# Attention over eight groups on one core: a shorter inverse square root, row maxima negated at once, and half of the query weights split one step later

## The chip, the cores and the metric

The kernel runs on one core of one Trainium2 chip. The metric is the device time of one execution in microseconds (us). Before the change three runs took 988.73, 989.47 and 993.34 us, so the median is 989.47 us.

## What is computed

Two layers act on x, 512 tokens (two batches of 256) of width 512. Each layer is a cross-attention block and a feed-forward block, each with a layer norm in front and a residual sum behind. The change touches only the third block, the layer norms and the norms of keys and queries:

```python
x = x + _L0_xattn_ref(_layernorm(x), ctx_4096, ...)        # one quantised matmul
x = x + _L0_ffn_ref(_layernorm(x), ...)                    # gated FFN, NF4 weights
x = x + _L1_xattn_ref(_layernorm(x), ctx_4096, ...)        # attention, below
x = x + _L1_ffn_ref(_layernorm(x), ...)                    # 16 experts and 4 shared

def _L1_xattn_ref(latents, context, Wq, Wk, Wv, Wo, q_norm_w, k_norm_w):
    kv = jnp.concatenate([context, latents], axis=1)       # 512 + 256 keys a batch
    q = rms_norm((latents @ Wq) by 32 heads of 128, q_norm_w)
    k = rms_norm((kv @ Wk) by 8 heads, k_norm_w);  v = kv @ Wv
    probs = softmax(qg @ k.T / np.sqrt(128))               # 4 query heads share a key head
    return (probs @ v) @ Wo
```

rms_norm multiplies by rsqrt(mean(x*x) + 1e-6) and _layernorm divides by the square root of the variance plus 1e-5.

## The kernel before

The engines run five instruction streams that meet through semaphores; each stream is written out in the order in which its engine runs it, and no scheduler moves anything. In order of time the program is: the quantised matmul, the FFN (14 units in 7 pairs, `pair`, with the context's values and keys projected between them), the projections of the own tokens, the attention, and the experts.

The attention has 8 groups g (one per key head), and each group has 16 steps n, for head h = n % 4 and token tile s = n // 4 (128 tokens). A step is a score matrix of 128 queries by 768 keys:

- TensorE (PE) computes the scores (`score`, L944 and L945: 3 products of 512 and 3 of 256 columns). Two score buffers alternate, so the scores of step n + 2 need the exponentials of step n. Then it does parts of older steps: a third of the values product (`attend`), one head of the output projection (`project_out`), and a piece of the query projection of the next group (`next_queries`, matmuls on L726, for k blocks 0 to 3 of the weights, three matmuls each).
- VectorE (DVE) takes the maximum of each row (`row_maximum`, L1370) and multiplies it by minus the query's inverse norm (`negate_maximum`, L1379). ScalarE (ACT) needs that for the exponential (L659).
- ACT then writes the high half of the probabilities (L432), GpSimd (POOL) the low half (L426), and SyncE (SP) starts a DMA that transposes both.
- DVE also adds an output projection to the residual (`add_attention`, L1397), splits outputs (`out_lo`, L1389), queries (`query_lo`, L1332) and weights: `wo_lo` (L1324) and `wq_lo` (L1318).

Weights are split in two 16-bit parts. For the query weights of group g + 2, `wq_part` on ACT and `wq_lo` on DVE do k blocks 0 and 1 at step 14 and k blocks 2 and 3 at step 15 of group g. PE uses blocks 0 and 1 at step 15 and blocks 2 and 3 at steps 0 and 1 of the next group. There is one buffer for them.

The inverse norms come from `rsqrt` (L1074 to L1096), a generator: an integer seed (L1077 shifts the bits right, L1080 multiplies by -1 and adds a constant), two refinements (L1084, L1087, L1091 or L1093) and a last product (L1096), ten instructions, each waiting for the one before it. It serves the five layer norms (two of them halves of the last), the norms of the keys (`key_rms`) and of the queries (`query_rms`). In the attention, `advance(k)` puts k of its instructions between others: before this change one stands between a row maximum and its negation, and `run(norm)` finishes it. The query's result goes to rq_next, and `use_query_rms` (L1346) scales it into rq_now at steps 0 and 2.

## Time and profile before

| | |
|---|---|
| median of 3 runs | 989.47 us |
| profiled execution, its own time | 988.46 us |
| its span | 986.4 us |
| PE busy | 912.7 us (93%) |
| DVE busy | 761.8 us (77%) |
| ACT busy | 619.4 us (63%) |
| POOL busy | 213.2 us (22%) |
| granted PE clock, mean | 0.983 |

The span is what the profile shows of the execution; 2.06 us of its own time lie around it. A busy share is an average over stages with different limits, so the stages are read apart. Step 0 of the first attention group begins at about 358 us and the last group's scores end at about 793 us. The second section of the page, in 40 slices of 24.7 us each, shows PE at nine tenths or full in nearly all slices from the fourth on.

### The profile page before, as it was taken

The page shows a single profiled execution, that of the slowest core. Times are in us where ns is not written, and L with a number is a line of the kernel's source. Part 1 is how long each engine was busy: PE and PEld are TensorE (multiplying, and loading weights), DVE is VectorE, ACT ScalarE, POOL GpSimd, SP SyncE. Part 2 cuts the span into 40 slices and gives each one's busy share as a digit, 9 for nine tenths or more (in the row PEclk, how much of TensorE's full clock was granted, in tenths as well). Part 3 has the DMA queues.
Part 4 walks back from the last instruction along what each step waited for, and adds up shares of the span by engine and source line. Part 5 has one row for each costly group of instructions (what it writes and reads, how often), then busy time and mean ns, then how long its engine had stood idle before and what let it go on. Part 6 is the DMA issues. An engine that isn't in the chain of part 4 may idle for free.

```text
span 986.4 us, 14185 instructions
## 1 busy us (share of the span) xinstructions
PE 912.7 (93%) x4248; PEld 448.9 (46%) x4248; DVE 761.8 (77%) x1375; ACT 619.4 (63%) x896; POOL 213.2 (22%) x145
## 2 busy tenths in 40 slices
PE   0898989999999979999999999999998988999998
PEld 0343434444445444455555545554554434434443
DVE  6899698998767465878778786878778776767776
ACT  4674878878548566777667676767666734333331
POOL 0000000000000014444444444454545520000000
PEclk9998999999999998999999999999999998999999
DMA  7522244333201008876777767776678861222301
GB/s 290 191 83 77 71 121 128 87 104 96 74 1 64 1 17 155 171 160 131 162 145 139 156 140 160 164 160 125 127 149 163 169 193 65 96 96 96 101 26 43
DMA packets 221588, 115.86 MB, mean 117 GB/s; under 512 B 203632, under 2 KB 203632, under 8 KB 221552
## 3 DMA queue, kind: packets, MB, share of 16 engines
q1 hardware_dynamic: 221552, 115.41, 48.9%
q8 instruction: 19, 0.31, 0.1%
q14 instruction: 17, 0.14, 0.0%
HBM read 64.01 MB, written 1.05 MB: 66 GB/s over the span
## 4 chain that ended last, share of the span: by engine, by line
issue 60%; POOL 19%; PE 17%; DVE 2%; ACT 1%; DMA 0%; POOLq 0%; SPq 0%; DVEq 0%; ACTq 0%
POOL arena L426 19%; PE psum L726 17%; ACT arena L432 1%; DMA arena<-wo 0%; DVE arena L1397 0%; DVE arena L1486 0%; POOLq L425 0%; SPq L363 0%; ACT arena L659 0%; DVE arena L1324 0%; DVE arena L1126 0%; DVE row_max L1370 0%; DVE bn L1109 0%; DVE arena L1389 0%; DVE arena L1495 0%
## 5 line engine op out<-in xcount | busy, mean ns | idle before, releaser
L726 PE MATMUL psum<-arena 128*128 128x512 f16 x2640 | 601.0, 381 | 29.0 <-DVE arena L1163 7.2
L726 PEld LDWEIGHTS psum<-arena 128*128 128x128 f16 (+1 forms) x2640 | 256.0, 98 | 339.1 <-issue 40.9
L426 POOL TENSOR_TENSOR arena<-arena 128x768 f16<-128x768 f32 x128 | 211.7, 1654 | 583.8 <-ACT arena L432 583.8
L432 ACT ACTIVATE arena<-arena 128x768 f16<-128x768 f32 (+2 forms) x212 | 193.1, 925 | 94.8 <-DVE arena L1492 72.6
L659 ACT ACTIVATE arena<-psum,neg_max,rq_now 128x768 f32<-128x768 f32 x128 | 126.7, 990 | 102.6 <-DVE neg_max L1379 99.4
L1370 DVE TENSOR_REDUCE row_max<-psum 128x1 f32<-128x768 f32 x128 | 122.2, 955 | 66.4 <-PE psum L945 66.0
L1157 DVE SCALAR_TENSOR_TENSOR arena<-arena 128x768 f32<-128x768 f32 x168 | 148.6, 952 | 12.8 <-ACT arena L483 12.5
L944 PE MATMUL psum<-arena 128*128 (+1 forms) x384 | 132.4, 381 | 2.7 <-ACT arena L659 2.7
L483 ACT ACTIVATE arena<-arena,curve_b 128x1536 f32<-128x1536 int32 (+1 forms) x84 | 127.6, 1566 | 3.4 <-DVE arena L1157 2.6
L432 ACT ACTIVATE arena<-psum 128x512 f16<-128x512 f32 (+3 forms) x126 | 72.2, 586 | 79.1 <-PE psum L726 68.0
L945 PE MATMUL psum<-arena 128*128 (+1 forms) x384 | 105.0, 274 | 0.0
L1397 DVE SCALAR_TENSOR_TENSOR arena<-psum,inv_sum,arena 128x512 f32<-128x512 f32 x128 | 95.4, 745 | 5.8 <-PE psum L726 2.6
L780 PE MATMUL psum<-arena 128*128 128x512 f32 x224 | 98.4, 592 | 0.0
L787 PE MATMUL psum<-arena 128*128 128x512 f32 x112 | 58.9, 675 | 11.3 <-DVE arena L1231 11.3
L780 PEld LDWEIGHTS psum<-arena 128*128 128x128 f32 x224 | 42.6, 190 | 53.2 <-issue 52.6
L1402 DVE SCALAR_TENSOR_TENSOR arena<-arena 128x1536 f16<-128x1536 f32 x20 | 35.1, 1757 | 35.2 <-ACT arena L432 35.2
L944 PEld LDWEIGHTS psum<-arena 128*128 (+1 forms) x384 | 40.2, 105 | 46.5 <-ACT arena L659 4.6
L1486 DVE SCALAR_TENSOR_TENSOR arena<-psum,combine,arena 128x512 f32<-128x512 f32 x80 | 54.3, 743 | 0.0
L945 PEld LDWEIGHTS psum<-arena 128*128 (+1 forms) x384 | 37.6, 98 | 14.1
L787 PEld LDWEIGHTS psum<-arena 128*128 128x128 f32 x112 | 23.3, 214 | 39.6 <-issue 29.3
L883 PEld LDWEIGHTS psum<-ones,arena 128*128 128x128 f32 x256 | 34.4, 196 | 6.7 <-ACT arena L515 2.1
L883 PE MATMUL psum<-ones,arena 128*128 128x1 f32 x256 | 31.2, 243 | 1.8 <-DVE arena L1246 1.8
(120 smaller groups left out, 538.5 us busy)
## 6 DMA issues: line engine op xcount, KB each, us to landing
arena<-experts SPq DMA_DIRECT2D x20, 768.0 KB, 4.4
arena<-codes SPq DMA_DIRECT2D x14, 768.0 KB, 5.8
arena<-absmax SPq DMA_DIRECT2D x28, 384.0 KB, 5.0
arena<-wq SPq DMA_DIRECT2D x8, 1024.0 KB, 6.1
arena<-wo SPq DMA_DIRECT2D x16, 512.0 KB, 4.6
arena<-ctx_t SPq DMA_DIRECT2D x1, 2048.0 KB, 12.3
arena<-wv SPq DMA_DIRECT2D x1, 2048.0 KB, 17.0
arena<-ctx SPq DMA_DIRECT2D x2, 1024.0 KB, 19.2
```

The lines of the kernel that those rows point to most:

```text
L426: pool.tensor_tensor(lo, probs[n % 2], hi, ALU.subtract).then_inc(probs_split, 1)
L432: nc.scalar.activation(o, i, ACT.Copy, scale=scale).then_inc(done, 1)
L483: nc.scalar.activation(target[name], source[name], ACT.Abs if name == "bend" else ACT.Square, scale=CURVES[name][0], bias=curve_b[:, f:f + ...
L659: nc.scalar.activation(probs[n % 2], SCORE[n % 2], ACT.Exp, scale=rq_now[:, h * TT + s:h * TT + s + 1], bias=neg_max[:, n % 4:n % 4 + 1], ...
L726: m = nc.tensor.matmul(o, lhs(a, k), rhs(b, k), start=first and n == 0, stop=last and n == total - 1)
L780: m = nc.tensor.matmul(o, w0[b][:, c + k * P:c + (k + 1) * P], xnT32[:, k, :], start=k == 0, stop=k == KD - 1)
L787: m = nc.tensor.matmul(DOWN[t], h0[b][:, t * P:(t + 1) * P], w0[b][:, 2 * D:3 * D], start=first, stop=True, skip_group_check=True)
L944: nc.tensor.matmul(o[:, 0:CTX], q, key_head(KTc[kb], g, b * CTX, CTX), start=p == 0, stop=p == parts - 1)
L945: m = nc.tensor.matmul(o[:, CTX:KEYS], q, key_head(KTl[kb], g, b * (KEYS - CTX), KEYS - CTX), start=p == 0, stop=p == parts - 1)
L1157: vec.scalar_tensor_tensor(o[:, r], in0[:, r], scalar, in1[:, r], op0, op1).then_inc(terms_combined, 1)
L1370: m = step.did(vec.tensor_reduce(row_max[:, c], SCORE[n % 2], AX, ALU.max))
L1397: vec.scalar_tensor_tensor(x_res[:, s, :], PROJ[h % 2], inv_sum[:, c:c + 1], x_res[:, s, :], ALU.mult, ALU.add)\
```

## The change

It has four parts.

1. `rsqrt` has nine instructions. The shift is gone, and the seed is one instruction that multiplies the bits by -0.5 and adds the constant. This holds wherever rsqrt is used. The last product may go to another tile.
2. `query_rms` leaves the division by 128 and the scale 128 ** -0.5 out by arithmetic (both cancel), and its last product goes straight to rq_now, so `use_query_rms` is gone.
3. The order of DVE in the attention: no `advance` between a row maximum and its negation, pieces of the norm only at steps 0, 8 and 9, the rest finished at steps 1 and 15. The wait for rq_ready stands in front of the negation at steps 0 and 2. The first instruction of `query_rms` (rq_v) still stands between maximum and negation at steps 0 and 8.
4. k blocks 2 and 3 of the query weights of the next group are split at step 0 of groups 1 to 6 (before: at step 15 of the group ahead), and PE projects k block 2 at step 1 and not at step 0. The first group keeps its own order.

The diff, cut to its core:

```diff
@@ scalar, attention
-                    if n in (14, 15) and has_wq:
-                        wq_part(g + 2, n - 14)
+                    if n == 14 and has_wq:
+                        wq_part(g + 2, 0)
+                    if n == 0 and has_q and not first:
+                        wq_part(g + 1, 1)
@@ tensor, attention
-                    if h == 0 and has_q and not (first and n == 0):
+                    if h == 0 and has_q and n > 0:
                         next_queries(g + 1, s, (2,))
+                    if n == 1 and has_q and not first:
+                        next_queries(g + 1, 0, (2,))
@@ vector, rsqrt
-                n = step.did(vec.tensor_scalar(t.bitcast(i32), v.bitcast(i32), 1, None, ALU.logical_shift_right))
-                yield
-                step.wait(n)
-                n = step.did(vec.tensor_scalar(y.bitcast(i32), t.bitcast(i32), -1.0, RSQRT_SEED, ALU.mult, ALU.add))
+                n = step.did(vec.tensor_scalar(y.bitcast(i32), v.bitcast(i32), -0.5, RSQRT_SEED, ALU.mult, ALU.add))
...
-                vec.scalar_tensor_tensor(y, t, 1.875, y, ALU.add, ALU.mult).then_inc(done, 1)
+                vec.scalar_tensor_tensor(y if result is None else result, t, 1.875, y, ALU.add, ALU.mult).then_inc(done, 1)
@@ vector, query_rms
-                vec.tensor_scalar(rq_v[:, c], SUMSQ[:, c], 1.0 / HD, RMS_EPS, ALU.mult, ALU.add).then_inc(sumsq_read, 1)
+                vec.tensor_scalar(rq_v[:, c], SUMSQ[:, c], 1.0, HD * RMS_EPS, ALU.mult, ALU.add).then_inc(sumsq_read, 1)
@@ vector, attention
-                    if n == 2:
-                        run(norm)
-                    used = use_query_rms(g, n // 2) if n in (0, 2) else None
-                    m = row_maximum(N, n, used)
+                    m = row_maximum(N, n)
...
-                    advance()
-                    negate_maximum(n, m)
+                    negate_maximum(g, n, m)
...
-                    advance(2)
+                    if n in (0, 8):
+                        advance(3)
                     outputs(g, n, first)
-                    advance(2)
+                    if n == 1 or n == 15:
+                        run(norm)
+                    if n in (0, 8):
+                        advance(2)
+                    if n == 9:
+                        advance()
...
-                    if n in (14, 15) and has_wq:
-                        wq_lo(g + 2, n - 14)
+                    if n == 14 and has_wq:
+                        wq_lo(g + 2, 0)
+                    if n == 0 and has_q and not first:
+                        wq_lo(g + 1, 1)
```

What stands in a row now is shown at two places. The first is DVE from the end of group 5 (step 15) to the second row maximum of group 6. The `arena<-arena 128x1024` rows are `wq_lo`, `arena<-psum,inv_sum,arena` is `add_attention`. Before:

```order
L1318 SCALAR_TENSOR_TENSOR arena<-arena 128x1024
L1457 REGISTER_ALU
L1457 COMPARE_AND_BRANCH
L1346 TENSOR_SCALAR rq_now<-rq_next 128x8
L1370 TENSOR_REDUCE row_max<-psum 128x1
L1338 TENSOR_SCALAR rq_v<-psum 128x8
L1077 TENSOR_SCALAR rq_t<-rq_v 128x8
L1379 TENSOR_SCALAR neg_max<-row_max,rq_now 128x1
L1080 TENSOR_SCALAR rq_next<-rq_t 128x8
L1084 SCALAR_TENSOR_TENSOR rq_t<-rq_next 128x8
L1397 SCALAR_TENSOR_TENSOR arena<-psum,inv_sum,arena 128x512
```

Now, for the same place, from the loop's last branch on (the line numbers are those of the changed kernel):

```order
L1453 COMPARE_AND_BRANCH
L1364 TENSOR_REDUCE row_max<-psum 128x1
L1339 TENSOR_SCALAR rq_v<-psum 128x8
L1373 TENSOR_SCALAR neg_max<-row_max,rq_now 128x1
L1081 TENSOR_SCALAR rq_next<-rq_v 128x8
L1085 SCALAR_TENSOR_TENSOR rq_t<-rq_next 128x8
L1088 TENSOR_TENSOR rq_t<-rq_t,rq_v 128x8
L1391 SCALAR_TENSOR_TENSOR arena<-psum,inv_sum,arena 128x512
L1092 SCALAR_TENSOR_TENSOR rq_next<-rq_t,rq_next 128x8
L1085 SCALAR_TENSOR_TENSOR rq_t<-rq_next 128x8
L1319 SCALAR_TENSOR_TENSOR arena<-arena 128x1024
L1364 TENSOR_REDUCE row_max<-psum 128x1
```

`wq_lo` has moved from ahead of the first row maximum to behind it, behind five instructions of the norm, and stands right ahead of the second row maximum.

The second place is PE in steps 0 and 1 of group 6: the end of the scores of step 0, what follows them, and what follows the scores of step 1. Before:

```order
L945 MATMUL psum<-arena 128x256
L726 MATMUL psum<-arena 128x512 x12
L944 MATMUL psum<-arena 128x512
L945 MATMUL psum<-arena 128x256
L944 MATMUL psum<-arena 128x512
L945 MATMUL psum<-arena 128x256
L944 MATMUL psum<-arena 128x512
L945 MATMUL psum<-arena 128x256
L726 MATMUL psum<-arena 128x512 x12
```

Now:

```order
L947 MATMUL psum<-arena 128x256
L728 MATMUL psum<-arena 128x512 x9
L946 MATMUL psum<-arena 128x512
L947 MATMUL psum<-arena 128x256
L946 MATMUL psum<-arena 128x512
L947 MATMUL psum<-arena 128x256
L946 MATMUL psum<-arena 128x512
L947 MATMUL psum<-arena 128x256
L728 MATMUL psum<-arena 128x512 x15
```

Three matmuls, k block 2 of the queries, have gone from step 0 to step 1; of the 15 there, the last six need the half that is split later.

## Rows read from the trace of the kernel before

**Rows 1.** Stretches: length, busy time by engine, clock, DMA share, GB/s.
```profile
360.00:414.00 54.00, 45.37 (x231) 23.83 (x230) 36.43 (x73) 38.91 (x62) 24.75 (x16) 0.94 0.71 139
524.00:578.00 54.00, 53.47 (x286) 27.86 (x286) 42.98 (x84) 38.10 (x62) 24.71 (x16) 1.00 0.71 148
740.00:794.00 54.00, 48.19 (x249) 23.64 (x247) 45.18 (x80) 40.60 (x65) 30.66 (x19) 1.00 0.83 157
```
**Rows 2.** Waits of PE from 414 to 738 us: total, times, longest.
```profile
PE psum L726 <- DVE arena L1318: 3.1, 5, 0.8
```
**Rows 3.** Timeline, steps 14 and 15: start, length, instruction, idle before.
```profile
520.55 1.22 DVE L1318 SCALAR_TENSOR_TENSOR arena<-arena 128x1024 f16<-128x1024 f32 x1
521.91 1.46 PE L726 MATMUL psum<-arena 128*128 128x512 f16 x6 [0.54 <-DVE arena L1318]
522.67 0.21 DVE L1379 TENSOR_SCALAR neg_max<-row_max,rq_now 128x1 f32<-128x1 f32 x1
```
**Rows 4.** Timeline, steps 0 and 1 of the group that follows.
```profile
524.99 2.75 PE L726 MATMUL psum<-arena 128*128 128x512 f16 x12
525.32 0.95 DVE L1370 TENSOR_REDUCE row_max<-psum 128x1 f32<-128x768 f32 x1
525.78 1.64 POOL L426 TENSOR_TENSOR arena<-arena 128x768 f16<-128x768 f32 x1 [1.72 <-ACT arena L432]
526.38 1.07 DVE L1077 TENSOR_SCALAR rq_t<-rq_v 128x8 int32<-128x8 int32 x1
527.37 0.20 DVE L1379 TENSOR_SCALAR neg_max<-row_max,rq_now 128x1 f32<-128x1 f32 x1
527.58 0.38 PE L944 MATMUL psum<-arena 128*128 x1
527.68 0.99 ACT L659 ACTIVATE arena<-psum,neg_max,rq_now 128x768 f32<-128x768 f32 x1 [1.98 <-DVE neg_max L1379]
528.00 0.75 DVE L1397 SCALAR_TENSOR_TENSOR arena<-psum,inv_sum,arena 128x512 f32<-128x512 f32 x1
529.80 1.64 POOL L426 TENSOR_TENSOR arena<-arena 128x768 f16<-128x768 f32 x1 [2.37 <-ACT arena L432]
```
**Rows 5.** Timeline, a weight split beside a POOL instruction.
```profile
778.48 1.65 POOL L426 TENSOR_TENSOR arena<-arena 128x768 f16<-128x768 f32 x1 [0.52 <-ACT arena L432]
779.38 1.83 DVE L1324 SCALAR_TENSOR_TENSOR arena<-arena 128x1024 f16<-128x1024 f32 x1 [0.57 <-ACT arena L432]
```
**Rows 6.** Timeline, steps 1 to 3 of the last group.
```profile
753.76 1.55 DVE L1096 SCALAR_TENSOR_TENSOR rq_next<-rq_t,rq_next 128x8 f32<-128x8 f32 x1
755.42 0.95 DVE L1370 TENSOR_REDUCE row_max<-psum 128x1 f32<-128x768 f32 x1
757.48 0.82 PE L726 MATMUL psum<-arena 128*128 128x512 f16 x3 [1.78 <-DVE arena L1397]
```
**Rows 7.** Timeline, the shift and the next instruction in a key norm.
```profile
125.83 0.17 DVE L1077 TENSOR_SCALAR k_t<-k_v 128x8 int32<-128x8 int32 x1
126.04 0.17 DVE L1080 TENSOR_SCALAR k_r<-k_t 128x8 int32<-128x8 int32 x1
```
**Rows 8.** Groups of instructions: the shift in the layer norms, count, busy and mean ns.
```profile
L1077 DVE TENSOR_SCALAR ln_t<-ln_v 128x4 int32<-128x4 int32 (+1 forms) x5 | 0.8, 170 | 0.2
```
**Rows 9.** Timeline of PE outside the attention: waits, and one group of matmuls without.
```profile
84.80 6.30 PE L787 MATMUL psum<-arena 128*128 128x512 f32 x8 [3.72 <-DVE arena L1231]
...
133.49 5.40 PE L787 MATMUL psum<-arena 128*128 128x512 f32 x8 [2.18 <-DVE arena L1231]
...
162.09 3.70 PE L787 MATMUL psum<-arena 128*128 128x512 f32 x8
...
249.87 5.40 PE L787 MATMUL psum<-arena 128*128 128x512 f32 x8 [2.35 <-DVE arena L1231]
...
295.61 5.34 PE L726 MATMUL psum<-arena 128*128 128x512 f16 x24 [1.34 <-DVE arena L1310]
...
819.17 1.97 PE L716 MATMUL psum<-ident,arena 128*128 128x128 f32 x8 [4.63 <-DVE arena L1126]
```

26 lines of the change are left out of this document (9 added, 17 removed).

## The prediction

> **What bounds the kernel now.** I first read the stretches of the attention. In a middle group PE is busy 53.47 of 54 us at full clock, DVE 42.98 and ACT 38.10 [rows 1]; the reader should see that PE has nothing left to gain there but half a microsecond. In the first group PE is busy 45.37 of 54 us and the granted clock is 0.94, in the last 48.19 of 54, and DVE comes to 45.18 there [rows 1]. Then I read who PE waits for in the five middle groups: in all 3.1 us, five times, always for `wq_lo` [rows 2]. The timeline says where: at step 15, and for the half that is split at step 14. DVE starts it at 520.55 and needs 1.22 us, and PE goes on at 521.91 after 0.54 us [rows 3]. Last I looked at PE's waits outside the attention [rows 9]: they are where DVE's inverse roots can be on the path. ACT's waits for a negated maximum (1.98 us for one, rows 4) are not a cost in the middle groups, because PE does not wait for ACT there [rows 2, 4].
>
> **The profiled time.** The durations are from an execution of 988.46 us (span 986.4). The median of the three runs is 989.47, 1.0 above. I sum against 988.46 and add 1.0 for the median.
>
> **Part 1, one instruction fewer in each inverse root.** The shift takes 0.17 us, and the next instruction starts 0.21 us after it [rows 7]; in the layer norms it takes 0.17 [rows 8]. I take 0.2 us each.
> Layer norms: there are five shifts [rows 8]. Two stand in the first 85 us, where DVE's stream leads to PE's wait of 3.72 us at 84.80; one stands ahead of the wait at 295.61, and one ahead of the wait of 4.63 us at 819.17 [rows 9]. The fifth, the front half of the last norm, lies beside output projections. So 4 x 0.2 = 0.8 us; between 0 (another wait takes over at each) and 1.0.
> Key norms in the FFN: six of them stand in DVE's stream between two pieces of weight decoding, and DVE's `activate` comes behind. PE waits for it 2.18 us at 133.49 and 2.35 at 249.87; three such waits in all, one in every second pair [rows 9]. The wait shrinks where there is one, and in the other pairs PE is the later one: 3 x 0.2 = 0.6 us; between 0 and 6 x 0.2 = 1.2.
> One key norm stands ahead of the wait of 1.34 us at 295.61 [rows 9]: 0.2 us. The key norms after it are hidden by PE, which runs without a wait until the attention.
>
> **Part 2, norms of the queries.** They lose two instructions each. In groups 1 to 6 PE's 53.47 us of work hide that: 0.
>
> **Part 3, nothing between maximum and negation.** Here a stall goes. At step 0 the shift sits ahead of the negation and takes 1.07 us instead of 0.17: it starts at 526.38, while POOL's instruction of 1.64 us runs from 525.78, and ends when that ends (527.42) [rows 4]. The negation follows at 527.37 and the exponential at 527.68. Without the shift it comes 1.05 us after the start of the maximum, at about 526.25, so 1.1 us earlier. Late next is PE itself: it started the next scores at 527.58 without a wait [rows 4], and needs this exponential only for step 2. Worth 0 in groups 1 to 6.
> In the last group PE has no queries to project, and there the norm does cost: its last product L1096 starts at 753.76, takes 1.55 us, the maximum of step 2 starts only at 755.42, and PE waits 1.78 us at 757.48 [rows 6]. In the new order the negation of step 1 and the addition to the residual come first, and then three small instructions. I place them: the first negation comes 1.3 us earlier, POOL's next run then starts at about 750.0 and holds two of the norm's instructions for its 1.64 us, so the second maximum comes about 1.5 us later than now, and the third (0.95 + 0.2 + 0.75 + 0.6 behind it) starts at about 754.4, which is 1.0 us earlier than 755.42. I take 1.0 us off; between 0 (the later maximum of step 1 eats it) and 1.78 + 0.5.
> In the first group the splitting of both weight halves and a stalled seed stand between the first two maxima. Five instructions instead of four follow there (+0.2), one is gone ahead (-0.2): 0, between -0.4 and +0.4.
>
> **Part 4, the second half of the weights at step 0.** The wait at step 15 is for the first half, which stays at step 14, so its 0.54 us stay: 0 here. What matters is the new place, six times (groups 1 to 6). I write its timetable on the clock of rows 4.
> PE: 12 matmuls from 524.99 to 527.58 are 0.216 us each. Now there are 9 at step 0, so the next scores start at 526.93; they are 3 x 0.216 + 3 x 0.108 = 0.97 us; then 9 matmuls of values and projection (1.94) and at 529.84 the first that needs the new split.
> DVE: the negation at 526.25. POOL's run for step 15 no longer waits for ACT's weight copy; it follows its negation at 522.67 by 2.43 us (as 529.80 follows 527.37), so it runs 525.10 to 526.74 [rows 3, 4]. It holds the seed until 526.74. Then two small instructions (0.4), 0.2 for the loop's registers, the addition 0.75, two more (0.4): `wq_lo` starts at about 528.4 and ends 1.22 later, at 529.6. That is 0.2 us before PE asks. Behind it in DVE's queue stands the maximum of step 1, which now starts at 529.6, 1.7 us after its scores end (527.9); its exponential is needed for the scores of step 3, two steps on, so PE does not wait for that. ACT's copy of these weights lies at about 525.0 to 526.0, ahead of an exponential that can't start before 526.5. On SP the load of the next weights needs this split at step 2: covered. So 0, with a cushion of 0.2 us; the ends are 0 and the price of the rival below.
>
> **Sum.** 988.46 - 0.8 - 0.6 - 0.2 - 1.0 = 985.9 us for the profiled execution, 986.9 for the median. All gains at their upper ends (1.0, 1.2, 0.2, 2.3, 0.4) would be 5.1 us, so 984.4.
>
> **A rule against the change.** The row: L1324, a split of the same shape as `wq_lo`, starts at 779.38 inside a POOL instruction that runs from 778.48 to 780.13, and takes 1.83 us [rows 5], not 1.22 [rows 3]. The Trainium skill (SBUF - State Buffer, Who interferes with whom) says that a VectorE instruction with two SBUF inputs contends with a GpSimd instruction that reads SBUF, and that whoever issues first keeps the shared pair for its whole length. By that rule, and the trace agrees with it in these rows, the moved `wq_lo` is safe if it issues ahead of POOL's run for step 0, and blocked if it issues behind it.
>
> **The rivals.**
> A, slower: the moved split loses that race. POOL's run for step 0 starts 2.43 us after the negation, at 528.7; `wq_lo` at 528.4 is 0.3 us ahead. If DVE is 0.3 us later than I place it, `wq_lo` is held until 530.35 and ends at about 531.5, and PE, which asks at 529.84, waits 1.7 us. Six groups: 10.2 us, less the gains of 2.6: 989.47 + 7.6 = 997. For it: a margin as small as my placing of registers. Against it: the order of the two is set by one common negation, so the margin should not drift, and PE being late would help.
> B, faster: fewer stretches at half clock. In the first group the clock is 0.94 of 54 us [rows 1], which costs 3.2 us, and it falls after PE's first waits. In the FFN eight matmuls take 5.40 us after a wait, and 3.70 without one [rows 9]: 1.7 us, three times. If the shorter waits leave the clock up at two or more of these places, 3.4 to 5 us are added to the gain: 982.7. Against it: the waits shrink by 0.2 of 2.2 us only, and in the first group hardly at all.
> C, nothing reaches the end: each wait that shrinks is replaced by one for ACT or for a DMA. 989.5. For it: in every other pair of the FFN PE already does not wait for DVE.
>
> **How the numbers follow.** Forecast 0.56, A 0.18, B 0.13, C 0.13. The predicted time is 986.9. The three runs before span 4.6 us, so about 0.5% (4.9 us) is what a measurement can tell from no change. The forecast's own range is 984.4 to 989.5. Faster by over 0.5% (below 984.5) is B and little else: 0.13. Slower by over 0.5% (above 994.4) is most of A: 0.16. Within: 0.71. The 8-in-10 range takes in part of A (some of the six groups lose the race) and part of B: 983.7 to 995.
>
> **What would show it.** In the profile after: the mean of the query norm's seed falls and no negation follows its maximum by more than about 1.2 us (part 3). PE's total wait for the weight split in the middle groups stays at about 0.5 to 0.7 us a group, at step 15 (part 4); a wait of more than 1 us at step 1, beside a split of more than 1.3 us, is rival A. PE's waits for `activate` are 2.0 to 2.2 us (part 1). In the last group the wait of 1.78 us shrinks by about 1. The half-clock stretches behind the FFN's waits and in the first group are still there, or B holds. The prediction is wrong if PE's waits in a middle group change by more than 0.3 us.

## The result: 982.9 us, and the profile of the changed kernel

The changed kernel takes 982.9 us in the median of seven executions (979.74 to 986.62), the kernel before 989.49 beside it. The ratio is 0.9929, 95% interval 0.9906 to 0.9951. The forecast was 986.9 us and "within 0.5%"; the measured time lies 0.8 us below the range (983.7 to 995.0), and the kernel is faster by about 0.7%. Twelve further executions (below) put the median of all nineteen at 983.8 us. The medians of the kernel before in all later comparisons lie between 988.35 and 989.03, so the change is worth about 5 us, not 2.6. The forecast had started from 989.47, which is 0.7 us above the 988.77 of those 136 executions.

The profiled execution of the changed kernel took 979.74 us (span 977.7), the second fastest of the nineteen; its total is therefore not compared. The page, the busy times (first two rows), and two groups of instructions (line, engine, operation, count | busy us, mean ns | idle ahead of it):

```profile
PE 909.0 (93%) x4248; PEld 447.8 (46%) x4248; DVE 739.5 (76%) x1326; ACT 620.5 (63%) x896; POOL 216.9 (22%) x145
PEclk9999999999999989999999999999999998999999
...
L426 POOL TENSOR_TENSOR arena<-arena 128x768 f16<-128x768 f32 x128 | 215.4, 1683 | 570.7 <-ACT arena L432 570.7
...
L661 ACT ACTIVATE arena<-psum,neg_max,rq_now 128x768 f32<-128x768 f32 x128 | 126.6, 989 | 91.7 <-DVE neg_max L1373 85.1
```

DVE has 22 us less to do and PE has the same 4248 matmuls. The groups of DVE's instructions on one line and shape show the stalls beside POOL; the seed of the query norm (L1081) and the first product (L1085):

```profile
L1085 DVE SCALAR_TENSOR_TENSOR rq_t<-rq_next 128x8 f32<-128x8 f32 x32 | 5.3, 167 | 1.1
L1081 DVE TENSOR_SCALAR rq_next<-rq_v 128x8 int32<-128x8 int32 x16 | 4.8, 300 | 0.0
```

The seed takes 300 ns in the mean; alone it takes 0.16 to 0.17. So it is still caught by POOL at some places, but now behind the negation instead of ahead of it.

The middle groups are as they were. PE's waits in them, grouped (us in total, times, longest), have the total and the number of [rows 2]:

```profile
PE psum L728 <- DVE arena L1319: 3.1, 5, 1.0
```

The same place in the timeline as [rows 3, 4]: steps 14 and 15 of one group and step 0 of the next (start, duration, engine, line, instruction, [idle before <- what ended it]):

```profile
515.08 1.46 PE L728 MATMUL psum<-arena 128*128 128x512 f16 x6 [0.52 <-DVE arena L1319]
...
519.63 0.21 DVE L1373 TENSOR_SCALAR neg_max<-row_max,rq_now 128x1 f32<-128x1 f32 x1 [0.25 <-DVE rq_v L1339]
519.76 0.16 DVE L1081 TENSOR_SCALAR rq_next<-rq_v 128x8 int32<-128x8 int32 x1
519.96 0.99 ACT L661 ACTIVATE arena<-psum,neg_max,rq_now 128x768 f32<-128x768 f32 x1 [0.88 <-POOL arena L426]
...
521.44 1.23 DVE L1319 SCALAR_TENSOR_TENSOR arena<-arena 128x1024 f16<-128x1024 f32 x1
522.08 2.09 POOL L426 TENSOR_TENSOR arena<-arena 128x768 f16<-128x768 f32 x1 [2.23 <-ACT arena L432]
522.59 0.95 DVE L1364 TENSOR_REDUCE row_max<-psum 128x1 f32<-128x768 f32 x1
```

The moved split (L1319) issues 0.64 us ahead of POOL's run and is not held: 1.23 us. POOL is the one that is held, 2.09 instead of 1.64 us. PE started nine matmuls at 521.07, at 0.216 us each, so it asked for the split at 523.01, and the split had ended at 522.67: 0.34 us to spare, where the forecast had 0.2. The negation starts 1.28 us after its maximum (518.35), a little above the 1.2 that the forecast named as the sign. (Its own timetable has a slip there: 525.32 + 1.05 is 526.37 and not 526.25.)

In the last group the first four steps now look like this:

```profile
740.15 0.95 DVE L1364 TENSOR_REDUCE row_max<-psum 128x1 f32<-128x768 f32 x1
740.50 1.64 POOL L426 TENSOR_TENSOR arena<-arena 128x768 f16<-128x768 f32 x1 [0.69 <-ACT arena L432]
...
741.24 0.21 DVE L1373 TENSOR_SCALAR neg_max<-row_max,rq_now 128x1 f32<-128x1 f32 x1
741.37 0.80 DVE L1081 TENSOR_SCALAR rq_next<-rq_v 128x8 int32<-128x8 int32 x1
...
743.38 0.17 DVE L1085 SCALAR_TENSOR_TENSOR rq_t<-rq_next 128x8 f32<-128x8 f32 x1
743.47 0.95 DVE L1364 TENSOR_REDUCE row_max<-psum 128x1 f32<-128x768 f32 x1
743.52 1.64 POOL L426 TENSOR_TENSOR arena<-arena 128x768 f16<-128x768 f32 x1 [1.38 <-ACT arena L432]
...
745.72 0.95 DVE L1364 TENSOR_REDUCE row_max<-psum 128x1 f32<-128x768 f32 x1
...
750.29 2.10 PE L728 MATMUL psum<-arena 128*128 128x512 f16 x9 [0.36 <-issue]
```

Only the seed is caught, for 0.80 us. In the kernel before three of the norm's instructions were caught, these two and the 1.55 us of [rows 6]:

```profile
746.59 0.95 DVE L1370 TENSOR_REDUCE row_max<-psum 128x1 f32<-128x768 f32 x1
...
747.42 1.64 POOL L426 TENSOR_TENSOR arena<-arena 128x768 f16<-128x768 f32 x1 [1.01 <-ACT arena L432]
747.65 1.44 DVE L1077 TENSOR_SCALAR rq_t<-rq_v 128x8 int32<-128x8 int32 x1
...
751.27 1.65 POOL L426 TENSOR_TENSOR arena<-arena 128x768 f16<-128x768 f32 x1 [2.21 <-ACT arena L432]
...
751.50 1.44 DVE L1087 TENSOR_TENSOR rq_t<-rq_t,rq_v 128x8 f32<-128x8 f32 x1
```

PE waited 0.24, 1.78 and 0.73 us there, and 0.32 later in the group. Now it waits 0.36, and 0.66 later.

In the FFN the three waits for `activate` have not shrunk. They were 2.18, 2.35 and 2.35 us, and still are. What shrank is the wait that stands in front of the first of them, for the copied keys (L509), ahead of PE's transposes; before, and then the changed kernel:

```profile
130.24 1.06 PE L800 MATMUL psum<-ident,arena 128*128 128x128 f32 x8 [0.37 <-ACT arena L509]
```

```profile
126.61 1.06 PE L802 MATMUL psum<-ident,arena 128*128 128x128 f32 x8 [0.16 <-ACT arena L509]
129.85 5.40 PE L789 MATMUL psum<-arena 128*128 128x512 f32 x8 [2.18 <-DVE arena L1232]
...
187.82 5.40 PE L789 MATMUL psum<-arena 128*128 128x512 f32 x8 [2.35 <-DVE arena L1232]
```

The six waits for copied keys in the FFN are 2.8 us in all now, 3.5 before. Transposes and `activate` both come 0.2 us earlier, so the wait between them keeps its length. From one of the three sets to the next it is 57.97 and 57.99 us now, against 58.19 twice.

**How the traces are compared.** Executions of one unchanged kernel differ by up to 12 us (981.6 to 993.8). They fall into groups; 136 executions of the kernel before lie mostly at 983.5 to 984.6, 986.3 to 987.6, 988.4 to 990.3 and 993.1 to 993.8 us. So each stage is read between two of PE's own waits that all traces have. PE's wait near 119 us to the one near 295 is the FFN. PE's wait at step 15 of group 5 (689.50 in the kernel before) to its wait ahead of the last output projections (794.79) is the last group with group 6; from there to the wait at the last layer norm (819.17) [rows 9] is the tail. Before and after, in us: FFN 176.30 and 175.66; five middle groups 279.46 and 279.37; last groups 105.29 and 102.91; tail 24.38 and 24.22.

Those stretches do not make up the difference of 8.7 us between the two spans. The larger part lies in two others, where PE's clock differs from trace to trace: from the wait near 84 us to the one near 119 (34.51 and 31.88 us), and the first attention group, from the wait near 357 us to step 15 (52.90 and 50.03). Over all traces the former takes 31.9 to 35.0 us and the latter 50.0 to 55.0, with no order by kernel.

### The profile page after: what moved, and what is told of

It is laid out like the page before. It is cut to its first block, busy times and chain, and to the rows that moved or that the text cites. A ratio compares the mean times of both kernels' runs of the same rounds, so it can differ in the third digit from the quotient of the medians.

```text
span 977.7 us, 14119 instructions
## 1 busy us (share of the span) xinstructions
PE 909.0 (93%) x4248; PEld 447.8 (46%) x4248; DVE 739.5 (76%) x1326; ACT 620.5 (63%) x896; POOL 216.9 (22%) x145
## 3 DMA queue, kind: packets, MB, share of 16 engines
HBM read 64.01 MB, written 1.05 MB: 67 GB/s over the span
## 4 chain that ended last, share of the span: by engine, by line
issue 59%; POOL 20%; PE 17%; DVE 2%; ACT 1%; DMA 0%; POOLq 0%; SPq 0%; DVEq 0%; ACTq 0%
POOL arena L426 20%; PE psum L728 17%; ACT arena L432 1%; DMA arena<-wo 0%; DVE arena L1391 0%; DVE arena L1482 0%; POOLq L425 0%; DVE arena L1127 0%; SPq L363 0%; ACT arena L661 0%; DVE arena L1325 0%; DVE row_max L1364 0%; DVE bn L1110 0%; DVE arena L1383 0%; DVE arena L1491 0%
## 5 line engine op out<-in xcount | busy, mean ns | idle before, releaser
L426 POOL TENSOR_TENSOR arena<-arena 128x768 f16<-128x768 f32 x128 | 215.4, 1683 | 570.7 <-ACT arena L432 570.7
L661 ACT ACTIVATE arena<-psum,neg_max,rq_now 128x768 f32<-128x768 f32 x128 | 126.6, 989 | 91.7 <-DVE neg_max L1373 85.1
L782 PE MATMUL psum<-arena 128*128 128x512 f32 x224 | 98.4, 592 | 0.0
L789 PE MATMUL psum<-arena 128*128 128x512 f32 x112 | 56.2, 649 | 11.3 <-DVE arena L1232 11.3
L885 PEld LDWEIGHTS psum<-ones,arena 128*128 128x128 f32 x256 | 33.5, 191 | 6.5 <-ACT arena L515 2.1
L1325 DVE SCALAR_TENSOR_TENSOR arena<-arena 128x1024 f16<-128x1024 f32 x16 | 20.1, 1259 | 16.7 <-ACT arena L432 16.7
```

Of the source, the lines that this page charges most:

```text
L426: pool.tensor_tensor(lo, probs[n % 2], hi, ALU.subtract).then_inc(probs_split, 1)
L661: nc.scalar.activation(probs[n % 2], SCORE[n % 2], ACT.Exp, scale=rq_now[:, h * TT + s:h * TT + s + 1], bias=neg_max[:, n % 4:n % 4 + 1], ...
L782: m = nc.tensor.matmul(o, w0[b][:, c + k * P:c + (k + 1) * P], xnT32[:, k, :], start=k == 0, stop=k == KD - 1)
L789: m = nc.tensor.matmul(DOWN[t], h0[b][:, t * P:(t + 1) * P], w0[b][:, 2 * D:3 * D], start=first, stop=True, skip_group_check=True)
```

## The experiments

Each group of kernels ran on one chip together with the kernel before, mostly 12 executions each. The diffs show the lines that matter. Each stretch is read from one trace of its kernel.

**e1: part 1 alone.** The shorter root everywhere, DVE's old order, the old splits.

```diff
-                n = step.did(vec.tensor_scalar(t.bitcast(i32), v.bitcast(i32), 1, None, ALU.logical_shift_right))
-                yield
-                step.wait(n)
-                n = step.did(vec.tensor_scalar(y.bitcast(i32), t.bitcast(i32), -1.0, RSQRT_SEED, ALU.mult, ALU.add))
+                n = step.did(vec.tensor_scalar(y.bitcast(i32), v.bitcast(i32), -0.5, RSQRT_SEED, ALU.mult, ALU.add))
```

> Only part 1: the inverse root of nine instructions, everywhere; order of the attention and splitting of weights as before. Theory T (the last group's order saves 2.7 us, the shorter roots about 1.4, the split nothing, and the rest of the 6.6 us is where the stretches at half clock fall): -1.4 us in what is fixed, so PE's wait milestones before the attention come 0.2 to 0.8 us earlier apart from clock, the last group keeps a wait over 1 us at steps 2 to 4; time 986 to 989. Rival R1 (the shorter root alone gives most of the gain, by way of the clock in the first 90 us): 983 to 985. Rival R4 (the later split gives it): 989.

Measured: 985.98 us, ratio 0.9952 (0.9929 to 0.9976). FFN 175.63 us; last groups 105.55, as before. Two of its twelve executions took 980.22 and 981.51 us at a mean clock of 0.991 and 0.989.

**e2: parts 2 and 3.** The changed kernel with the shift back and the splits back at steps 14 and 15; the query norms still lack their scaling.

```diff
-                    if n == 14 and has_wq:
-                        wq_lo(g + 2, 0)
-                    if n == 0 and has_q and not first:
-                        wq_lo(g + 1, 1)
+                    if n in (14, 15) and has_wq:
+                        wq_lo(g + 2, n - 14)
```

> Only parts 2 and 3: the order of VectorE in the attention and the root going straight to rq_now, with the shift still in each inverse root and the weights split at steps 14 and 15 as before. Theory T: the last group loses its waits at steps 2 to 4 (2.4 of 2.75 us or more gone), middle groups keep 0.4 to 0.9 us each at step 15; time 985.5 to 988. R1: 989. R4: 989.

Measured: 987.46 us, ratio 0.9984 (0.9960 to 1.0008). FFN 176.27 us, last groups 102.81: the order and the missing scaling together make all of the gain in the last groups and none in the FFN.

**e3: the later split alone.** The kernel before with only the new place of the second half.

```diff
-                    if n in (14, 15) and has_wq:
-                        wq_lo(g + 2, n - 14)
+                    if n == 14 and has_wq:
+                        wq_lo(g + 2, 0)
+                    if n == 0 and has_q and not first:
+                        wq_lo(g + 1, 1)
```

> Only part 4: second half of the query weights split at step 0, k block 2 projected at step 1; root and order as before. Theory T: PE's waits in the middle groups stay at step 15 and the last group keeps its 2.75 us; but the old order puts a stalled seed and the old rq_now scaling around the split, so a wait at step 1 of up to 1.5 us a group can appear; time 989 to 998. R4 (this part gives the gain): 983 to 985.

Measured: 988.37 us, ratio 0.9986 (0.9964 to 1.0009). Middle groups 279.68 us against 279.46, last groups 105.65. Part 4 is worth nothing either way, and the wait at step 1 that was feared did not come.

**e4: the new order in the last group alone,** in the kernel before; its root of ten instructions and the scaling at step 2 stay.

```diff
-                    advance()
+                    if has_q:
+                        advance()
                     negate_maximum(n, m)
...
+                    elif n == 1:
+                        run(norm)
```

> The kernel before with the new order of VectorE in the last group alone (ten-instruction roots and the scaling at steps 0 and 2 kept). Theory T: PE's waits at steps 2 to 4 of that group fall from 2.75 us to under 1, so -1.8 to -2.7 us and 986.8 to 987.7. Rival (the first group's order or the middle groups' order gives the gain of the order): 989.5.

Measured: 988.56 us, ratio 1.0003 (0.9978 to 1.0029). Last groups 104.26 us, 1.0 below the kernel before, where 1.8 to 2.7 were expected: a miss. At step 1 one product of the norm was still caught by POOL (1.52 us), and PE waited 0.99 and 0.73 us. By these traces the order alone is about half of the gain there, and e2 has the rest; the changed kernel's own two traces (102.91 here and 103.55 in e6) show how far one trace can be trusted.

**e5 and e6: both kernels again, unchanged.**

> The kernel before, unchanged, for a second trace and the granted clock of each run. If the places of the half-clock stretches vary from execution to execution (theory T), the stretch behind PE's wait at 84.8 us or the one in the first attention group (370 us) is elsewhere or missing here, and times differ by up to 4 us with the mean clock (0.982 to 0.988). If they belong to the program (rival), all stretches are at the places of the first trace and the time is 989.5.

> The changed kernel, unchanged, for a second trace. Theory T: the milestone at PE's wait near 84 us is either 84.0 with a full clock behind it or the same with 2.6 us of half-clock loss behind it; last group's waits at 0.36 us again. Rival (the change itself keeps the clock up in the first 90 us): full clock behind 84.0 again. Time 980 to 987.

Measured: the kernel before 984.33 us against its own 988.94, ratio 0.9974 (0.9952 to 0.9997); the changed one 983.96, ratio 0.9952 (0.9931 to 0.9972). A kernel came out 0.26% faster than itself, with an interval that does not reach 1. Differences under about 0.3% between medians of twelve say nothing here, and that is the size of e2, e3 and e4. The trace of e6 shows what else can happen in the FFN (the second unit of three pairs):

```profile
133.51 3.70 PE L789 MATMUL psum<-arena 128*128 128x512 f32 x8 [2.18 <-DVE arena L1232]
...
189.77 3.70 PE L789 MATMUL psum<-arena 128*128 128x512 f32 x8 [1.98 <-DVE arena L1232]
...
246.05 3.70 PE L789 MATMUL psum<-arena 128*128 128x512 f32 x8 [1.97 <-DVE arena L1232]
```

These eight matmuls take 5.40 us in the trace of the kernel before [rows 9] and of the changed one; here they take 3.70, and the FFN takes 170.55 us, 5.1 less. That is what rival B foresaw at all three of its places in the FFN. But the execution is not faster for it: it took 982.95 us, and the first traced one of the same kernel 979.74. PE's half clock fell elsewhere. The stretch from 84 to 119 us and the first attention group, in the first trace of the changed kernel and then in e6 (interval, length, busy us of PE, PEld, DVE, ACT, POOL; granted clock, DMA share, GB/s):

```profile
84.00:115.88 31.88, 31.20 (x97) 13.71 (x97) 24.61 (x31) 19.91 (x17) 0.00 (x0) 1.00 0.34 99
353.08:403.11 50.03, 43.63 (x225) 22.41 (x225) 32.55 (x62) 37.28 (x59) 23.01 (x14) 0.93 0.67 136
```

```profile
84.75:119.54 34.79, 34.11 (x97) 14.77 (x97) 24.79 (x31) 19.91 (x17) 0.00 (x0) 0.92 0.32 91
351.63:406.59 54.96, 46.79 (x225) 23.82 (x226) 32.46 (x62) 37.41 (x59) 23.02 (x14) 0.88 0.63 124
```

The two are 2.9 and 4.9 us longer in e6, at lower clocks. The second traces also show that the places of the half clock vary in one kernel, as e5 and e6 were meant to find out: the set behind the wait near 85 us takes 6.30 and 5.20 us in the kernel before, 3.67 and 6.58 in the changed one.

**e7: the old order in the last group,** in the changed kernel.

```diff
+                    if n == 2 and not has_q:
+                        run(norm)
                     m = row_maximum(N, n)
...
+                    if not has_q:
+                        advance()
                     negate_maximum(g, n, m)
```

> The changed kernel with VectorE's order of the kernel before in the last group alone (its root still of one instruction less and without the scaling). If the 2.4 us that the stretch from 689.5 to 794.8 gained belong to the last group's order, this stretch takes 104.8 to 105.4 us here instead of 102.9, TensorE's waits in the last group come back to about 2.7 us (0.2 + 1.8 + 0.7) and the median is 2 to 2.5 us above the changed kernel's. If the shorter root alone makes the gain, the stretch stays at 102.9 to 103.5. Everything ahead of 689.5 unchanged.

Measured: 983.66 us, ratio 0.9946 (0.9919 to 0.9974), last groups 103.64 us. This is a miss: 104.8 to 105.4 was expected if the order makes the gain, 102.9 to 103.5 if the shorter root does. DVE at steps 0 to 2 of the last group:

```profile
745.66 1.23 DVE L1081 TENSOR_SCALAR rq_next<-rq_v 128x8 int32<-128x8 int32 x1
...
749.30 1.44 DVE L1094 SCALAR_TENSOR_TENSOR rq_t<-rq_t 128x8 f32<-128x8 f32 x1
...
750.78 0.17 DVE L1097 SCALAR_TENSOR_TENSOR rq_now<-rq_t,rq_next 128x8 f32<-128x8 f32 x1
750.90 0.75 DVE L1391 SCALAR_TENSOR_TENSOR arena<-psum,inv_sum,arena 128x512 f32<-128x512 f32 x1
751.46 1.64 POOL L426 TENSOR_TENSOR arena<-arena 128x768 f16<-128x768 f32 x1 [0.74 <-ACT arena L432]
751.57 0.95 DVE L1364 TENSOR_REDUCE row_max<-psum 128x1 f32<-128x768 f32 x1
```

Two stalls come back, but not the third: with two instructions fewer (the shift and the scaling) the norm has ended at 750.95, half a microsecond before POOL's third run, and nothing of it stands between that run and the maximum of step 2. In e1 the scaling still stood there and took 1.56 us. So the order and the missing instructions each remove the last stall, and undoing the order gives back only part of the gain.

**e8: rival A made true.** The moved split behind the negation of step 1.

```diff
+                    if n == 1 and has_q and not first:
+                        wq_lo(g + 1, 1)
...
-                    if n == 0 and has_q and not first:
-                        wq_lo(g + 1, 1)
```

> The changed kernel with the moved split of the query weights' second half put behind the negation of step 1 instead of at the end of step 0, so that it runs behind GpSimd's subtraction or after it, as the slower rival of the prediction supposed. That rival priced a lost race at 1.7 us in each of 6 groups. If the 0.34 us that the split has to spare before TensorE asks is all the cover there is, TensorE waits 1 to 2.5 us for it in each middle group and the kernel takes 5 to 12 us more (989 to 996). If the later place is hidden after all (the score products of step 1 and the output products lie before it), less than 0.5 us in a group.

Measured: 995.39 us (989.63 to 998.11), ratio 1.0055 (1.0029 to 1.0081). Step 1 of a middle group:

```profile
524.73 1.64 POOL L426 TENSOR_TENSOR arena<-arena 128x768 f16<-128x768 f32 x1 [2.22 <-ACT arena L432]
525.07 0.21 DVE L1373 TENSOR_SCALAR neg_max<-row_max,rq_now 128x1 f32<-128x1 f32 x1
525.20 2.25 DVE L1319 SCALAR_TENSOR_TENSOR arena<-arena 128x1024 f16<-128x1024 f32 x1
...
527.59 1.46 PE L728 MATMUL psum<-arena 128*128 128x512 f16 x6 [1.77 <-DVE arena L1319]
```

The split issues 0.47 us behind POOL's run, is held until that ends at 526.37, and takes 2.25 us. PE waits 1.77 us in five groups and 1.42 in the sixth, 10.3 in all, and the kernel loses 11.6 us against the changed one.

**e9: the first half at step 13,** where ScalarE need not wait for the last query product.

```diff
-                    if n == 14 and has_wq:
+                    if n == 13 and has_wq:
                         wq_lo(g + 2, 0)
```

> The changed kernel with the first half of the next query weights rounded and split at step 13 instead of 14 (its last reader is the product of step 11, so ScalarE need not wait for the last query product). In the changed kernel TensorE waits for this split at step 15 in six groups: 0.97, 0.95, 0.52, 0.42, 0.62 and 0.63 us, 4.1 in all. If these waits end there, the kernel gains 3 to 4 us (about 980 in the median). Rival: the work of 1.06 us on ScalarE and 1.23 on VectorE only moves the wait a step ahead, into the scores or the maximum of steps 13 and 14, as other groups of instructions there have no room: gain under 1 us, with waits of 0.3 to 0.9 us in step 14.

Measured: 982.59 us, ratio 0.9934 (0.9905 to 0.9962), beside 983.66 for e7, measured together with it. PE's waits in the middle groups are not gone:

```profile
PE psum L729 <- DVE arena L1392: 4.3, 6, 1.5
```

They are now for an addition to the residual (L1392), which stands ahead of the query products in the same step 15; in all they are 4.3 us, as against 4.8 in the changed kernel's first trace. That the wait would only move is what the rival expected, though it had it at step 14.

**e10 and e11: three instructions more, and three fewer, in the key norms.** e10 repeats one product three times; e11 leaves the first refinement out, so its key norms are coarse.

```diff
-                yield from rsqrt(k_r[buf][:, :], k_v[:, :], k_t[:, :], k_rstd)
+                yield from rsqrt(k_r[buf][:, :], k_v[:, :], k_t[:, :], k_rstd, None, 3)                # e10
+                yield from rsqrt(k_r[buf][:, :], k_v[:, :], k_t[:, :], k_rstd, None, 0, (RSQRT_S,))    # e11
```

> The changed kernel with three instructions more in each inverse root of the key norms (one product repeated three times, the result the same), 3 x 0.16 to 0.2 us later in each. TensorE waits for these norms at 3 places between 119 and 295 us, so if each instruction there is on the path the stretch from 119 to 295 takes 3 x 3 x 0.2 = 1.5 to 1.8 us more (177.2 to 177.5 instead of 175.7), and the norms before 357 cost nothing. If they are hidden, the stretch stays at 175.4 to 175.9. If the length of these waits also decides whether TensorE keeps its full clock there, no execution of this kernel shows a mean clock above 0.988.

> The changed kernel with a root of three instructions fewer in the key norms alone (the first of its two refinements left out, so these roots are coarse). With three more, the stretch from TensorE's wait near 119 us to the one near 295 took 178.5 instead of 175.7 us, 1.5 of it from the instructions and 1.3 from a longer stretch of half clock. If the instructions are on the path in both directions, three fewer take 1.2 to 1.8 us off (174.0 to 174.5 at the same clock). If in addition shorter waits let TensorE keep its full clock behind them, more executions than before (9 of 67 of all kernels with the changed root, 2 of 153 of all with a longer one, had a mean clock of 0.989 or more) are at 0.989 and above, and the median falls by 2 us or more below the changed kernel's 983.8. If the wait is then ended by something else than the norm (ScalarE, the weights), nothing changes.

Measured: e10 988.55 us, ratio 0.9996 (0.9971 to 1.0021), as slow as the kernel before though it has the new order; e11 979.61 (978.37 to 981.44, and one execution of 2469 us set aside), ratio 0.9927 (0.9897 to 0.9958). PE's second units in e10, then in e11:

```profile
191.70 6.68 PE L789 MATMUL psum<-arena 128*128 128x512 f32 x8 [2.35 <-DVE arena L1236]
...
251.56 5.40 PE L789 MATMUL psum<-arena 128*128 128x512 f32 x8 [2.35 <-DVE arena L1236]
```

```profile
131.97 3.70 PE L789 MATMUL psum<-arena 128*128 128x512 f32 x8 [1.93 <-DVE arena L1236]
...
187.65 5.40 PE L789 MATMUL psum<-arena 128*128 128x512 f32 x8 [1.85 <-DVE arena L1236]
...
245.01 3.70 PE L789 MATMUL psum<-arena 128*128 128x512 f32 x8 [1.85 <-DVE arena L1236]
```

e10's FFN takes 178.46 us, 2.80 more than 175.66: 1.28 of that is the one set of 6.68 instead of 5.40 us, 0.29 goes off because the first set takes 5.11, and 1.8 are instructions. e11's FFN takes 170.45: 3.4 less because two of the three sets run at full clock, and 1.8 less from instructions. The key norm's instructions are on the path in both directions, 0.6 us for three at each of the three waits. The other half of what was expected of e11 failed: none of its eight other executions has a mean clock of 0.989 or more, yet they take 978.4 to 981.4 us. The mean clock of a whole execution is a blunt measure of what happens in the FFN; the sets of eight matmuls in the traces show it.

**e12: the shorter root outside the attention alone,** in the kernel before (the query norms keep their shift).

```diff
-                return rsqrt(rq_next[:, c], rq_v[:, c], rq_t[:, c], rq_ready)
+                return rsqrt(rq_next[:, c], rq_v[:, c], rq_t[:, c], rq_ready, True)    # True: with the shift
```

> The kernel before with the root without the shift in the layer norms and key norms alone; the query norms of the attention keep their shift and their scaling, and VectorE's order and the splits stay. The shorter root everywhere took 1.9 us off the median of its pool (985.98 against that kernel's own 988.85: 2.9). If that gain comes from the layer norms and the FFN, as the prediction had it (its sum there was 1.6 us), this kernel has the same: 985.5 to 986.8, with a stretch from 119 to 295 of 175.6 us at the clock of the kernel before (176.3 there). If the query norms in the attention make it, this kernel stays within 0.5 us of the kernel before. Mean clocks of 0.989 and more would appear here too, if it is the key norm's length that allows them.

Measured: 984.49 us, ratio 0.9964 (0.9937 to 0.9991). FFN 175.66 as in the changed kernel, last groups 105.64 as in the kernel before. Four of twelve executions took 979.2 to 980.7 us at a clock of 0.989 to 0.991. The time is below the 985.5 to 986.8 us that were expected and 4.1 below the kernel before, and the root's instructions are worth 1.2: 0.6 in the FFN, 0.16 in the tail and about 0.4 ahead. A difference of 0.3% (3 us) between medians of twelve is noise, as e5 shows, so this hints at a gain beyond the instructions and does not show it.

**e13 and e14: work in the waits.** In both kernels PE gets seven products of 128x512 that nothing reads, ahead of the second unit of each pair from pair 1 on.

```diff
                     transpose_keys(i - 1, (KV0, KV1))
+                    pe.wait_ge(gate_activated, 2 * i + 2)
+                    for _ in range(7):
+                        nc.tensor.matmul(GATE, w_k[0][:, 0, :P], w_k[0][:, 0, :512], start=True, stop=True)
                 down(2 * i + 1, 1)
```

> The changed kernel with TensorE kept at work while it waits for the activation of each pair's second unit from pair 1 on: once ScalarE has read the gate, 7 products of 128x512 fp16, about 1.6 us, go into the gate's bank, where nothing reads them before the next gate overwrites it. They lie inside waits of 1.9 to 2.4 us, so they cost nothing. If TensorE's half-clock stretches of 5.40 us (3.70 at full clock) come from these waits, they go in every execution: 1.7 to 2.1 us each, 5.1 to 6 us in all where they stood, a median of 979 to 980 us, and a narrower spread. If the stretches have nothing to do with the waits, the times stay as those of the changed kernel (median 983.8, 979.7 to 986.6). If the extra products only shift the half clock to a later place, the stretch from 119 to 295 is shorter and another one longer by as much.

> The kernel before with the same products in the same waits. If the half-clock stretches in the FFN are as frequent in it as its traces suggest (three of 1.7 us in each), it gains as much as the changed kernel or more, 5 to 6 us to about 983. The difference between this kernel and the changed one with the same products is then what the change does without the clock: 3.3 us by the stretches of the traces (0.6 in the FFN, 0.2 to 0.4 in the layer norms, 2.4 in the last group). If the whole difference of 5 us remains, the change gains 5 us in instructions and the clock is no part of it.

Measured: e13 980.94 us (980.15 to 982.10, six executions), ratio 0.9933 (0.9913 to 0.9953); e14 984.90 (980.46 to 988.70), ratio 0.9963 (0.9938 to 0.9988). The FFN's stretch in the changed kernel, then in e13 and in e14 (interval, length, busy us of PE, PEld, DVE, ACT, POOL; granted clock, DMA share, GB/s):

```profile
115.80:291.50 175.70, 167.29 (x504) 76.50 (x504) 150.21 (x243) 129.23 (x155) 0.00 (x0) 0.97 0.31 87
```

```profile
118.90:290.90 172.00, 169.77 (x546) 79.14 (x547) 149.57 (x243) 128.72 (x156) 0.00 (x0) 1.00 0.31 89
```

```profile
118.90:291.40 172.50, 170.08 (x546) 78.96 (x547) 150.95 (x251) 128.80 (x156) 0.00 (x0) 1.00 0.31 88
```

With 42 matmuls more, the stretch is 3.7 us shorter and its clock 1.00 instead of 0.97. Between e14 and e13 the FFN differs by 0.50 us (172.44 and 171.94), the last groups by 1.5 (105.68 and 104.16), the medians by 4.0 and the means by 3.2. e13's gain over the changed kernel is 2.9 us and not the 5.1 expected: three sets at full clock would save 5.1, but the seven products also stand ahead of three second units where PE had not waited, and lengthen those (171.94 us against the 170.55 of e6). e14 gains 3.45 us over the kernel before, where 5 to 6 were expected. The products leave the half clock outside the FFN as it was: from 84 to 119 us the two traces take 33.26 us (e14) and 34.55 (e13), in the first attention group 50.10 and 52.12. Whether some of the half clock moved from the FFN into the first group can't be told from one trace each.

**e15: e9 with the same products.**

> The changed kernel with the first half of the weights rounded and split at step 13 and the same products in the FFN's waits. The earlier half alone gave 982.59 against 983.66 for the kernel beside it, but its waits only moved from step 15 into step 14. If that 1 us was the clock's luck, this kernel is within 0.5 us of the changed kernel with the products alone; if it is a gain, 1 us below it.

Measured: 980.80 us, ratio 0.9943 (0.9922 to 0.9965), against 980.94 for e13. The earlier half shows no gain; e9's lead of 1 us is within the scatter. e13 and e15 are the fastest of the kernels that compute everything, about 3 us below the changed one.

## Why the prediction was wrong, and where it was right

Two steps of the forecast failed: the term of 1.0 us for the last group, which gave 2.1, and the clock of PE, which the sum held at nothing because the waits shrink by only 0.2 us.

**Where the 5 us lie.** The sum of 986.9 us against the 983.8 of nineteen executions: the sum starts from 989.47 us, 0.7 above the kernel before in the long run, the last group was put at 1.0 us and gave 2.1, and part 1 was put at 1.6 and gave 1.2. That leaves 1.7 us (986.9 - 0.7 - 1.1 + 0.4 = 985.5), for which the sum has no term. The 982.9 us of the first seven executions lie within the scatter of the nineteen (979.7 to 986.6).

**Part 1, FFN and layer norms: nearly right in size, wrong on the wait.** The forecast took 0.8 us for four layer norms and 0.8 for the key norms. The three key norms in the FFN gave 0.63 us against 0.6, but PE's waits for `activate`, foretold as 2.0 to 2.2 us, stayed at 2.18, 2.35 and 2.35; the wait for the copied keys ahead of them shrank. The two terms of 0.2 us ahead of the wait at 295.61 gave nothing: that wait is 1.33 us after 1.34, and the stretch from the last set to it is 45.73 us after 45.74. The tail shrank by 0.16 us. Ahead of the FFN the wait near 84.8 us comes about 0.4 us earlier in the mean of the traces with the shorter root, which is within their scatter (84.0 to 86.1). That makes 1.2 against 1.6.

**Part 2, the query norms, at nothing: right in groups 1 to 6,** but wrong in the last group, where without the scaling the norm is clear of POOL's third run even in the old order (e7 against e1). The forecast gave part 3 alone the credit.

**Part 3, the middle groups at nothing: right.** The exponential at step 0 starts 1.6 us after its maximum (519.96 less 518.35) instead of 2.36 [rows 4], ACT's idle time ahead of its exponentials is 91.7 us (102.6 before), and PE's waits in the five groups are 3.1 us as before.

**Part 3, the last group: a term of the right kind, mis-sized. This step failed.** The forecast was 1.0 us. Six traces with the old order take 105.3 to 105.7 us for the last groups, in the mean 105.5, and six with the new one 102.8 to 104.3, in the mean 103.4: 2.1 us. The forecast had POOL's second run hold two instructions of the norm; it holds none. That run was placed well, 2.3 us behind the first negation, and it comes 2.28 behind (743.52 and 741.24). But the first run starts 0.35 us behind the first maximum (740.50 and 740.15) where it was 0.83 in the kernel before (747.42 and 746.59), which the forecast did not foresee. So the seed is free about half a microsecond earlier, the last instruction ahead of the second run starts 0.14 us before it (743.38), and three follow when it has ended. The third maximum starts 5.57 us behind the first, instead of 8.83 before. How thin this is shows in e11, where the same instruction starts 0.13 us behind the run (745.00 and 744.87), takes 1.53 us, and the last groups take 104.25 us. Part 2's missing scaling has a share in the 2.1 us: the order alone gave about 1 (e4).

**Part 4 at nothing, and rival A: right.** The cushion was 0.34 us (forecast 0.2) and the lead over POOL 0.64 (forecast 0.3), e3 shows no effect, and e8, which puts the split at another place behind POOL's start, shows the price of the lost race: forecast 1.7 us a group, measured 1.77. The rule of the Trainium skill (SBUF - State Buffer, Who interferes with whom), that the one of the two engines that issues first keeps the shared pair of ports, agrees with both: L1319 ahead of POOL takes 1.23 us and POOL 2.09, L1319 behind POOL takes 2.25.

**The clock was put at nothing in the sum. This is the other step that failed, as far as the record shows.** The forecast gave rival B 0.13 with the reason that the waits shrink by only 0.2 of 2.2 us, and took it as a case that holds or doesn't, in every execution. Full clock at its places in the FFN holds in a share of them. In the six traces with a longer root all 18 sets take 5.1 us or more; in the eight with a shorter one and no added work 13 of 24 do, in e6, e8 and e9 none. Executions with a mean clock of 0.989 or more: 5 of 196 with a longer root, 13 of 87 with a shorter one. B's price, 1.7 us a set, is right in the FFN, but it is not what the execution gains, for e6 lost 2.9 and 4.9 us elsewhere. What is left for the clock by subtraction is 1.7 us in the median (1.4 in the mean: 4.7 less 3.3). The added work points the same way and no further: between e14 and e13 3.2 us remain in the mean, with a 95% interval (by resampling the executions) of about 1.5 to 4.8, and 4.0 in the median. So a gain of 1 to 2 us by the clock fits all the figures, and none of them shows it by itself. The forecast's range should have had a mixture of its likeliest case and B in it, and not B's tail.

**What stays open.** That the half clock behind these waits goes when work fills them is shown in the FFN: with work in the waits the stretch is at 1.00 in all three traces (e13, e14, e15), and e14 has the longer root, with which all 18 sets were slow. Why a shorter root should matter is not. It isn't the length of the wait in front of a set: the changed kernel's are those of the kernel before, and in e6 the first is 2.18 us with 3.70 behind it. What came earlier in the execution may decide. The four traces without added work that have a set at full clock in the FFN (e6, e8, e9, e11) all took 34.4 us or more from 84 to 119 us, and the three with a shorter root and 33.5 or less there (the changed kernel, e1, e12) have none; but e7, with 34.6, has none either. No run tests it.

## What to carry to other kernels

When a kernel's executions fall into groups, compare stretches between two waits that both traces have, all of them from start to end: what one stretch gains at full clock another can lose. Give a rival that acts in some executions a share of the median, not a chance of all or nothing. When an instruction gets shorter, ask which wait ends with it: a wait between two things that both move keeps its length. Where small instructions of one engine race a long run of another, count which of them start inside it: each costs up to the whole run, a few tenths of a microsecond decide, and two edits can each remove the same stall, so that undoing one shows little. A wait in front of a busy TensorE stretch can cost more in clock than in time, and harmless work put into it (1.67 us, seven products) gave back about 3 us.

## What was not expected of the hardware

- One kernel, unchanged, gave 984.33 us in the median of twelve and 988.94 in 23 others on the same chip.
- Of DVE's small instructions only the 8-element ones of the norm with all operands in SBUF were held by POOL (up to 1.64 us, e5 and e1). The negation between them, one element a row, took 0.20 to 0.22 us and the reciprocal of 4 elements 0.17 us, also with POOL running.
- A held POOL is as real as a held DVE: 2.09 us instead of 1.64 beside a split that issued first.
- A half-clock stretch can be longer than the 1.7 us that it was priced at: in e10, behind the same wait of 2.35 us, the same eight matmuls took 6.68 us.
